# Holding back the first weight stores until the second subtile of x has landed

### Which function is being tuned?

```python
def reference(x, w_qkv, w_out, alpha, beta, w_gate, w_up, w_down):
    # x [16, 2048, 1024] f32, 16 heads of 64
    q, k, v = split(x @ w_qkv, 3)
    q, k = elu(q) + 1, elu(k) + 1
    for d in (sigmoid(alpha), sigmoid(beta)):        # a decay per head
        run_kv[t] = d * run_kv[t - 1] + (k * v)[t]
        run_k[t] = d * run_k[t - 1] + k[t]
        o_d = q * run_kv / clip(sum_head(q * run_k), 1e-6)
    x = layernorm(x + concat(o_a, o_b) @ w_out)
    h = silu(x @ (w_gate / 127).T) * (x @ (w_up / 127).T)   # int32 weights
    return layernorm(x + h @ (w_down / 127).T)
```

### Which lines change?

Before its first weight store, SyncE waits until all four parts of the x of subtile 1 have landed (each adds 16 to the semaphore). SyncE issues in order, so that everything behind this wait in its list waits as well.

```diff
--- before.py
+++ after.py
@@ -657,6 +657,7 @@
             s.dma_start(out=out_d[SEQ - 1, r0:r0 + 128, :],
                         in_=work[:, c * DM:(c + 1) * DM]).then_inc(s_fin, 16)
 
+        s.wait_ge(s_xbf[1], 64)
         for i in range(12):
             store_wq(i)
         for n in range(NR0):
```

### What did one profiled run look like?

How to read it: one execution, slowest core, us unless ns; L and a number is a source line. 1 busy time by engine, 2 the same in 40 slices (tenths; PEclk the granted TensorE clock), 3 DMA queues, 4 the chain that set the end, 5 groups by cost and what they waited for, 6 DMA issues and landing times.

```text
span 1671.1 us, 23241 instructions; the slowest of 8 cores (1660.5 to 1671.1 us)
## 1 busy us (share of the span) xinstructions
PE 1600.4 (96%) x7394; PEld 721.5 (43%) x7394; DVE 914.1 (55%) x1166; ACT 698.3 (42%) x812; POOL 81.0 (5%) x148
## 2 busy tenths in 40 slices
PE   5788899999999999999999999999999999999998
PEld 2333344344444444444444444444444444444443
DVE  4986763457644566446735476355764556622212
ACT  3444653235623555136551265424562355511312
POOL 3011000201000000001000010000100000000000
PEclk9998999999999999999999999999999999999999
DMA  9999969997558575566665674665755645453831
GB/s 176 200 209 190 217 169 259 218 244 224 166 162 211 154 228 171 157 177 179 187 177 152 176 214 142 188 159 164 217 170 163 174 146 181 125 155 85 290 114 51
DMA packets 161448, 298.35 MB, mean 179 GB/s; under 512 B 67123, under 2 KB 67124, under 8 KB 161332
## 3 DMA queue, kind: packets, MB, share of 16 engines
q1 hardware_dynamic: 140596, 242.34, 49.1%
q0 software_dynamic: 20736, 54.54, 18.1%
HBM read 276.89 MB, written 46.14 MB: 193 GB/s over the span
## 4 chain that ended last, share of the span: by engine, by line
PE 83%; DMA 6%; ACT 6%; SPq 3%; issue 2%; POOL 0%; DVE 0%; ACTq 0%; DVEq 0%; POOLq 0%
PE C_ps L860 17%; PE D_ps L860 16%; PE A_ps L842 11%; PE C_ps L986 8%; PE D_ps L986 8%; PE B_ps L842 5%; PE C_ps L963 5%; PE D_ps L963 5%; DMA ring<-wq 3%; DMA ring<-wo 2%; ACT junk L1104 1%; ACT L1141 1%; SPq L571 1%; PE B_ps L923 1%; DMA ring<-wo_s 1%
## 5 line engine op out<-in xcount | busy, mean ns | idle before, releaser
L860 PE MATMUL C_ps<-y1T,wg_buf 128*128 128x512 bf16 x1488 | 351.9, 379 | 10.3 <-ACT sgb L1141 10.3
L860 PE MATMUL D_ps<-y1T,wu_buf 128*128 128x512 bf16 x1488 | 352.8, 380 | 0.0
L1281 DVE TENSOR_TENSOR hbuf<-D_ps,sgb 128x512 bf16<-128x512 f32 x192 | 130.8, 684 | 203.1 <-PE D_ps L860 109.5
L1141 ACT ACTIVATE sgb<-C_ps,cv_sb 128x512 bf16<-128x512 f32 x192 | 129.2, 687 | 248.4 <-PE C_ps L860 247.5
L860 PEld LDWEIGHTS C_ps<-y1T,wg_buf 128*128 128x128 bf16 x1488 | 144.5, 98 | 189.4 <-issue 17.3
L860 PEld LDWEIGHTS D_ps<-y1T,wu_buf 128*128 128x128 bf16 x1488 | 146.0, 98 | 176.8 <-issue 2.2
L1104 ACT ACTIVATE junk<-work,stat 128x1024 bf16<-128x1024 f32 x60 | 68.8, 1147 | 345.7 <-DVE stat L1262 218.0
L986 PE MATMUL C_ps<-ring,hbuf 128*128 128x512 bf16 x624 | 185.6, 379 | 0.0
L986 PE MATMUL D_ps<-ring,hbuf 128*128 128x512 bf16 x624 | 185.6, 379 | 0.0
L842 PE MATMUL A_ps<-xT,wq_buf 128*128 128x512 bf16 x800 | 182.1, 381 | 0.3 <-ACT ring L1059 0.3
L963 PE MATMUL C_ps<-ring,concat 128*128 128x512 bf16 x480 | 145.9, 386 | 13.0 <-DMA ring<-wo 9.8
(11 more groups left out here) (180 smaller groups left out, 1391.6 us busy)
## 6 DMA issues: line engine op xcount, KB each, us to landing
wg_buf<-wg_s SPq DMA_DIRECT2D x84, 512.0 KB, 4.2
wu_buf<-wu_s SPq DMA_DIRECT2D x84, 512.0 KB, 4.9
ring<-wd_s SPq DMA_DIRECT2D x150, 256.0 KB, 2.9
wq_buf<-wq_s SPq DMA_DIRECT2D x72, 512.0 KB, 3.5
ring<-wo_s SPq DMA_DIRECT2D x112, 256.0 KB, 3.1
out<-work POOLq DMA_DIRECT2D x28, 512.0 KB, 7.9
xy<-x POOLq DMA_DIRECT2D x32, 256.0 KB, 17.2
ring<-wd POOLq DMA_DIRECT2D x32, 256.0 KB, 11.7
```

The costliest lines, as they stand in the source:

```text
L860: m = t.matmul(ps[:, U % 2 * 512:U % 2 * 512 + 512], wbuf[:, woff + ki * 128:woff + (ki + 1) * 128], y1T[:, ki * ST:(ki + 1) * ST], start= ...
L1141: s.activation(sgb[U % 4][:], C_ps[:, U % 2 * 512:U % 2 * 512 + 512], AF.Silu, scale=cvap("inv127")).then_inc(a_sil, 1)
L1281: v.tensor_tensor(hbuf[:, a * ST:(a + 1) * ST], D_ps[:, U % 2 * 512:U % 2 * 512 + 512], sgb[U % 4][:], OP.mult).then_inc(v_h, 1)
```

### What were the times without the change?

| | us |
|---|---|
| median of 3 runs | 1675.7 (1675.25 to 1678.53) |
| the profiled execution's own time | 1672.64 |
| its span on the slowest core | 1671.1 (cores: 1660.5 to 1671.1) |
| TensorE busy | 1600.4 (96%) |
| VectorE busy | 914.1 (55%) |
| ScalarE busy | 698.3 (42%) |

### Did it help?

The edit hardly moved the run time (-0.49%).

| | before | changed |
|---|---|---|
| median of 7 runs each, us | 1675.7 | 1668.75 |
| ratio | 1 | 0.9951 (95% interval 0.9927 to 0.9974) |
| span of the slowest core in the profile, us | 1671.1 | 1667.2 |
| mean span of the eight cores in the profile, us | 1664.9 | 1661.5 |

The kernel became faster by about 0.5%; the prediction had 1675.0 us with a lower bound of 1671.0. The ratio leaves out runs in which the cores of a die ran slow, which the medians include. One remark on the size: of 23 later runs of the kernel before, six had no core with a mean granted TensorE clock under 0.985, and their median is 1672.7 us; in the others at least one pair of neighbouring cores was lower, often at 0.974 to 0.980. Of the changed kernel's seven runs five had no such core, with a median of 1667.5 us. So some 5 of the 7 us stand without the clock.

What follows compares the result with a forecast made beforehand. The prediction took the DMA engines as the bound: 8.4 us freed for the second x, TensorE 1 to 3 us earlier at the output projection, all lost to a longer wait there; forecast 1675.0 us, range 1671.0 to 1678.5.

Steps and rivals of the forecast that it cites:

- the two waits that the change takes from TensorE: TensorE's prologue: waits of 3.69 us for the second x and 1.50 us for the third weights go, 5.2 us.
- the deferred stores: First six weight stores, about 3 MB, moved behind the second x's landing; claimed to drain by about 70 us.
- The sum: Ahead of the output projection's last weights: 105 us of casts, 34 us of stores, some 5 us start; landing at 146.5.
- one price of 7.0 us per MB: DMA in the first 200 us: casting loads of x and weights, 153.4 us for 21.85 MB.
- the prediction's own 2.8 us per MB: DMA in the first 200 us: stores and loads on the hardware queue, 48.6 us for 17.42 MB.
- The six stores: First weight stores, six times 0.5 MB, moved behind the second x; claimed to free 8.4 us before its landing.
- the other side: End of kernel: the output projection weights' landing moves forward too, 3 us reach the end, 1671.5 us; faster by over 0.2%: 0.18.
- the landing near 146 us: Last of the output projection's second-half weights, issued at 117.84 us, 28.70 us to land; forecast to stay at 146.5.

Runs made afterwards that it cites:

- the kernel with the copies of x late: Kernel before plus six 512 KB copies of the first x to scratch, issued behind the stores of the output projection's first-half weights, near 96 us; 1679.99 us, one run.

### Why was the prediction wrong?

**The main cause.** Holding the first weight stores back lets the casting loads run ahead: the last tile of the output projection's weights, for which TensorE waits, is loaded 3.6 us earlier (138.6 instead of 142.2 us, mean of the cores), the product behind it starts 4.5 us earlier (141.7 instead of 146.2), and the cores end 3.4 us earlier in the profiles. The timed medians, 1675.7 and 1668.75 us, differ by 7 us. Where no core had a lower mean granted TensorE clock (under 0.985), six later runs of the kernel before have a median of 1672.7 us, and five of the changed kernel 1667.5 us, a difference of about 5. What causes the lower clock is open. Full clock on all cores was had by 6 of 23 runs of the kernel before, and by 12 of 19 with the first stores held (the changed kernel, and its variant with TensorE's transposes held back); that the held stores bring this about is not shown.

**What was right.** The prediction said that the DMA engines bound the front and that an earlier TensorE alone would gain nothing. With TensorE's transposes held to 49.9 us by a wait of their own, the changed kernel still took 1669.9 us, 0.9960 of the kernel before (0.9939 to 0.9980), and the product behind the last tile still started at 141.1 us, although TensorE began the output projection at 102.2 instead of 99.3 us. So the two waits that the change takes from TensorE, 3.69 and 1.50 us, are not the gain.

**The step that failed.** The prediction held that the deferred stores drain by about 70 us, that all of their volume still lies ahead of the last tile, and that its landing therefore stays. They drained only in part, and part of the stores' volume fell behind the last tile. At 60 us the stores were 1.61 MB behind the kernel before, at 100 us 0.75 and at 130 us 0.76 MB, and the loads were still 0.59 MB ahead at 130 us. From 60 to 100 us the changed kernel's two DMA queues had packet counts of 911 and 909, then 694 and 689: each was served one for one while both had work. The Trainium skill says the same in DMA: Bandwidth & Descriptors, section Queues, rings and completion order: an engine goes round between its queues packet by packet; the equal counts of this trace agree. Stores of 256 KB took 29.9 us from issue to landing instead of 11.3. The sum also kept one price of 7.0 us per MB for the loads wherever the stores stand, and they came out cheaper.

**The sum, redone.** When the loads reached the last tile, 12.40 MB had gone over the hardware queue instead of 12.86. At the prediction's own 2.8 us per MB, 0.46 MB is 1.3 us of the 3.6. The rest, some 2.3 us, shows in the trace as loads that cost less: 6.77 instead of 6.91 us of the engines' packet time per MB up to 130 us, which is 2.2 us over 15.72 MB. This arises while the stores are held or few: by 60 us the loads had cost 6.50 instead of 6.85 us per MB. No run isolates this second part, so that the split is read from traces and not tested. Six more copies at the start of the kernel before delayed the last tile's load by 10.2 us for 3.02 MB, 3.4 us per MB, which is again more than the stores' own packets take. That other held stores move the landing too was tested: with only three later stores (of the up weights) held back in the kernel before, the product behind the last tile started at 142.8 us with TensorE's prologue no earlier; the time of that kernel was inconclusive, 1.0016 (0.9976 to 1.0056).

**Sizes that were off.** The second x landed 11 us earlier instead of 8.4. The six stores are 3.15 MB, not 3, and a store beside the loads cost them 11.0 / 3.15 = 3.5 us per MB, more than the 2.8 us of its own packets. TensorE reached the output projection 4.5 us earlier (99.3 instead of 103.8), not 1 to 3.

**What had been named as the other side.** The prediction's one sentence for a faster end, that the landing near 146 us moves forward as well since casts without stores run better early, is what happened, and its reason is the larger part of the sum above; it had 1671.5 us for it.

### What carries over to other kernels?

When the DMA engines are full, a sum of bytes does not yet fix when a load lands: ask which transfers are served ahead of it, since a store that nobody needs soon can be held until the loads that somebody waits for have a lead. The lead need not last: here it was gone by 150 us, behind the tile that it was for, which was loaded at 138.6 us. And it holds only while no load waits long for a held store: with 3 MB more held in the changed kernel, a load waited 22.3 us for the store that frees its buffer, and the product behind the last tile started at 152.4 us instead of 141.7. Compare packet counts per queue in a stretch: in the changed kernel equal counts (911 and 909) went with stores that took 29.9 us to land, a sign that both queues had work waiting.

### What did the runs show of the hardware?

TensorE's granted clock had a third value beside half and full speed. In the kernel with the copies of x late, from the view by stretches (start and end, length, then busy times of TensorE, its weight loads, VectorE, ScalarE and GpSimd, the granted clock, the DMA share and GB/s), core 0 and then core 2:

```profile
70.00:80.00 10.00, 8.98 (x41) 3.90 (x40) 9.59 (x10) 3.29 (x4) 1.06 (x2) 1.00 1.01 215
...
70.00:80.00 10.00, 10.00 (x39) 4.14 (x38) 9.59 (x9) 1.33 (x3) 0.53 (x1) 0.81 1.03 216
160.00:180.00 20.00, 18.39 (x94) 8.62 (x92) 17.84 (x18) 11.52 (x15) 1.06 (x2) 0.81 1.02 181
...
250.00:300.00 50.00, 49.27 (x230) 22.14 (x229) 23.44 (x31) 17.39 (x18) 5.01 (x10) 1.00 1.00 235
```

Core 2 was at 0.81 of full speed (2.4 GHz) from 60 us until past 200 us, but for 3 us at half speed near 87 us, and was at full speed in the stretch from 250 us; TensorE was busy for 123.4 of the 128 us from 92 to 220 us. Core 0 was at full speed from 70 to 80 us. The Trainium skill, TensorE: Matmul & The Clock Gate, section Seeing it yourself, names a current limit of 13/16 (0.8125) that takes the whole die. The value agrees, the extent does not: here the cores went in neighbouring pairs, 2 and 3, 4 and 5, 6 and 7, and cores 0 and 1 of the same die stayed at 0.995 and 0.993 over the run.
